# Two in-flight U chunks, one early tile per chunk, and batch 1 of x turned by VectorE, in a conditional low-rank and modulated projection

### What is the reference?

```python
# layer 0: a low-rank residual whose left factor U comes from the condition
U = (cond @ W_dec + b_dec).reshape(B, 513, 30)       # W_dec is 256 x 15390, 15.8 MB
p = einsum('bik,kj->bij', U, V)
x = x + einsum('bsd,bde->bse', x, p[:, :-1]) + p[:, -1][:, None, :]
# layer 1: a modulated and demodulated projection
s = cond @ (affine_w / 16).T + affine_b
d = rsqrt(sum((weight[None] * s[:, None, :]) ** 2, axis=2) + 1e-8)
y = einsum('blc,oc->blo', x * s[:, None, :], weight) * d[:, None, :]
x = x + clip(y + bias, -256, 256)
```

### What does the change do?

- x of batch 0 is asked for once affine_w has landed, no longer with it.
- Chunk q of W_dec is asked for once chunk q - 2 has landed (and chunk 1 once x of batch 0 has landed); before, only the three buffers held it back.
- x of batch 1 is loaded in the quadrant layout of later batches (four transfers of 256 KB) after chunk 2, and VectorE turns it into `xt_early[1]`; before, one transfer of 1024 KB after chunk 3, turned by TensorE, copied out by VectorE.
- x of batch 3 is asked for once that of batch 2 has landed.
- TensorE's order becomes one chunk, one early tile, with the `va` product after tile (0, 3); all of `turn_u` stands after the first of the four input blocks of tile (1, 3), `next_h(2)` after it, then the rest of that tile. Tile (1, 3) is written to `r_ps`, so `turn_u` has two banks instead of three.
- VectorE turns x of batch 2 between the last four additions of b_dec; ScalarE's order follows. In the first step after, tile (2, 1) comes ahead of `next_h(3)`.

```diff
--- before.py
+++ after.py
@@ -84,7 +84,7 @@
         z_blocks = [sb(f"z_blocks{n}", [P, TB, RUN]) for n in range(2)]
 
         w_rows = z_blocks[0][:, :, :].rearrange("p (t n) k -> p t (n k)", t=NT)
-        early_rows = [buf[:, :, :].rearrange("p (t n) k -> p t (n k)", t=NT) for buf in x_blocks]
+        first_rows = x_blocks[0][:, :, :].rearrange("p (t n) k -> p t (n k)", t=NT)
         v_raw = z_blocks[1][:, 0:4, :].rearrange("p n k -> p (n k)")
         v_perm = z_blocks[1][:, 4:8, :].rearrange("p n k -> p (n k)")
         turned = [z_blocks[1][:, 8 + n, :] for n in range(2)]
@@ -107,7 +107,7 @@
         h_ps = pb("h_ps", [P, S])
         y_ps = [pb(f"y_ps{n}", [P, S]) for n in range(2)]
         r_ps = pb("r_ps", [P, S])
-        turn_ps = (*y_ps, r_ps)
+        turn_ps = y_ps
         last_ps = (y_ps[1], r_ps)
 
         cond_loaded = sem("cond_loaded")
@@ -199,7 +199,6 @@
         x_v = x.rearrange("b (n r) (a k) -> b a r n k", r=Q, a=QUADS)
         out_v = out.rearrange("b (n r) (a k) -> b a r n k", r=Q, a=QUADS)
         w_v = weight.rearrange("(t p) c -> p t c", p=P)
-        early_v = x.rearrange("b (t p) c -> b p t c", p=P)
         affine_v = affine_w.rearrange("(x p) m -> p x m", p=P)
         dec_v = w_dec.rearrange("(m p) n -> p m n", p=P)
         dec_blocks = dec_v[:, :, 0:C * K].rearrange("p m (a t h n) -> p m a h t n", a=QUADS, t=CT, n=CHUNK)
@@ -217,7 +216,7 @@
                 step(b, last=b == B - 1)
 
         def early_bank(e, t):
-            return y_ps[1][:, :] if (e, t) == LATE[-1] else xt_ps[:, t, :]
+            return r_ps[:, :] if (e, t) == LATE[-1] else xt_ps[:, t, :]
 
         def store_half(eng, b, m, some_quads):
             part = slice(m * TB // 2, (m + 1) * TB // 2)
@@ -238,7 +237,12 @@
                 for a in range(QUADS):
                     eng.dma_start(x_blocks[b % 2][quads[a], :, :], x_v[b][a]).then_inc(x_loaded[b % 2], 16)
 
+            def chunk_landed(q):
+                eng.wait_ge(dec_loaded[q % DEC_BUFS][MT - 1], 16 * (q // DEC_BUFS + 1))
+
             def load_dec(q):
+                if q >= 2:
+                    chunk_landed(q - 2)
                 if q >= DEC_BUFS:
                     eng.wait_ge(u_made, q - DEC_BUFS + 1)
                 for m in range(MT):
@@ -247,16 +251,19 @@
 
             eng.dma_start(cond_rows[:, :], cond).then_inc(cond_loaded, 16)
             eng.dma_start(affine_rows, affine_v).then_inc(affine_loaded, 16)
-            eng.dma_start(early_rows[0], early_v[0]).then_inc(x_loaded[0], 16)
+            eng.wait_ge(affine_loaded, 16)
+            eng.dma_start(first_rows, x[0].rearrange("(t p) c -> p t c", p=P)).then_inc(x_loaded[0], 16)
             eng.wait_ge(weight_loaded, 16)
             for q in range(CHUNKS):
+                if q == 1:
+                    eng.wait_ge(x_loaded[0], 16)
                 load_dec(q)
-                if q == 3:
-                    eng.dma_start(early_rows[1], early_v[1]).then_inc(x_loaded[1], 16)
-
-            eng.wait_ge(dec_loaded[(CHUNKS - 2) % DEC_BUFS][MT - 1], 16 * ((CHUNKS - 2) // DEC_BUFS + 1))
+                if q == 2:
+                    load_x(1)
+
+            chunk_landed(CHUNKS - 2)
             load_x(EARLY)
-            eng.wait_ge(xt_turned, CT * 2)
+            eng.wait_ge(x_loaded[0], 16 + 16 * QUADS)
             load_x(EARLY + 1)
             for b in range(EARLY + 2, EARLY + 4):
                 eng.wait_ge(xt_turned, CT * (b - 1))
@@ -410,19 +417,19 @@
             keep_early_y(0, 2)
             keep_rows(3)
             keep_early_y(0, 3)
-            keep_rows(4)
             for c in range(CT):
                 split_early_x(1, c)
-            keep_rows(5)
-            keep_early_y(1, 0)
             eng.wait_ge(va_done, 1)
             for e in range(EARLY):
                 for g in range(3):
                     last = eng.activation(va_stat[e][g * GR:(g + 1) * GR, :], h_ps[e * GR:(e + 1) * GR, :],
                                           ACT.Identity)
                 last.then_inc(va_hi_done, 1)
+            keep_rows(4)
+            keep_rows(5)
+            keep_early_y(1, 0)
+            keep_early_y(1, 1)
             keep_rows(6)
-            keep_early_y(1, 1)
             keep_rows(7)
             copy_xt(EARLY, 0)
             keep_early_y(1, 2)
@@ -490,19 +497,20 @@
                                   ALU.subtract)\
                     .then_inc(w_lo_done, 1)
 
-            def keep_early_x(b, c):
-                eng.wait_ge(rows_turned, CT * b + c + 1)
-                eng.tensor_copy(xt_early[b][:, c, :], xt_ps[:, c, :]).then_inc(xt_turned, 1)
+            def keep_first_x(c):
+                eng.wait_ge(rows_turned, c + 1)
+                eng.tensor_copy(xt_early[0][:, c, :], xt_ps[:, c, :]).then_inc(xt_turned, 1)
 
             def turn_x(b, c):
                 if c == 0:
-                    eng.wait_ge(x_loaded[b % 2], 16 + 16 * QUADS * (b // 2))
+                    eng.wait_ge(x_loaded[b % 2], 16 * QUADS * (b // 2 + b % 2) + (16 if b % 2 == 0 else 0))
                 if b in (EARLY, EARLY + 1) and c == 0:
                     eng.wait_ge(u_made, CHUNKS - 1 + b - EARLY)
                 if b >= EARLY + 2:
                     eng.wait_ge(xt_copied, CT * (b - 2 - EARLY) + c + 1)
                     eng.wait_ge(h_done, b - 2 - EARLY + 1)
-                eng.transpose(xt[b % 2][:, c, :].rearrange("p (n r) -> p n r", r=Q), x_blocks[b % 2][:, :, c * Q:(c + 1) * Q])\
+                to = xt_early[b] if b < EARLY else xt[b % 2]
+                eng.transpose(to[:, c, :].rearrange("p (n r) -> p n r", r=Q), x_blocks[b % 2][:, :, c * Q:(c + 1) * Q])\
                     .then_inc(xt_turned, 1)
 
             def split_early_x(b, c):
@@ -548,12 +556,12 @@
             eng.scalar_tensor_tensor(s_tab[:, :, :], turned[0].rearrange("p (c b) -> p c b", c=CT), GAIN,
                                      cols[:, 0:CT].unsqueeze(2).broadcast_to([P, CT, BG]),
                                      ALU.mult, ALU.add).then_inc(s_ready, 1)
-            keep_early_x(0, 0)
-            keep_early_x(0, 1)
+            keep_first_x(0)
+            keep_first_x(1)
             split_early_x(0, 0)
-            keep_early_x(0, 2)
+            keep_first_x(2)
             split_early_x(0, 1)
-            keep_early_x(0, 3)
+            keep_first_x(3)
             split_early_x(0, 2)
             split_early_x(0, 3)
             eng.wait_ge(s_ready, 1)
@@ -589,18 +597,15 @@
                                                     s_tab[:, c, e:e + 1], vt_hi[:, c, ranks].bitcast(fp32),
                                                     ALU.mult, ALU.subtract)
             last.then_inc(vt_lo_done, 1)
-            keep_early_x(1, 0)
+            turn_x(1, 0)
             for c in range(1, CT):
-                keep_early_x(1, c)
+                turn_x(1, c)
                 split_early_x(1, c - 1)
             split_early_x(1, CT - 1)
             for e in range(EARLY):
                 eng.wait_ge(va_hi_done, e + 1)
                 eng.tensor_tensor(va_stat[e][group1, :], h_ps[e * GR:(e + 1) * GR, :],
                                   va_stat[e][group1, :].bitcast(fp32), ALU.subtract).then_inc(va_ready, 1)
-            for c in range(CT):
-                turn_x(EARLY, c)
-
             eng.wait_ge(u_zeroed, 1)
             eng.wait_ge(bdec_loaded, 16 * QUADS)
             for n, k0 in enumerate(range(0, K, KB)):
@@ -608,14 +613,16 @@
                 eng.wait_ge(u_turned, n + 1)
                 eng.tensor_tensor(
                     u_all[:, :, k0:k0 + ranks, :].rearrange("p t k b -> p k t b"),
-                    turn_ps[n % 3][:, 0:ranks * P].rearrange("p (k t b) -> p k t b", k=ranks, t=CT)[:, :, :, 0:B],
+                    turn_ps[n % 2][:, 0:ranks * P].rearrange("p (k t b) -> p k t b", k=ranks, t=CT)[:, :, :, 0:B],
                     bdec_col[:, :, k0:k0 + ranks].rearrange("p t k -> p k t").unsqueeze(3)
                     .broadcast_to([P, ranks, CT, B]), ALU.add).then_inc(u_kept, 1)
+                if n >= U_BANKS - CT:
+                    turn_x(EARLY, n - (U_BANKS - CT))
             stack_h(EARLY)
             for c in range(CT):
+                split_x1(EARLY, c)
+            for c in range(CT):
                 turn_x(EARLY + 1, c)
-            for c in range(CT):
-                split_x1(EARLY, c)
             for c in range(CT):
                 eng.tensor_copy(x1t[EARLY % 2][:, c, :], xt_ps[:, c, :]).then_inc(x1_kept, 1)
             stack_h(EARLY + 1)
@@ -846,12 +853,14 @@
                            stop=True).then_inc(late_rank, 1)
 
             def late_h(e):
+                if e == 0:
+                    eng.wait_ge(early_y_kept, NT * EARLY)
                 if e >= 1:
                     eng.wait_ge(late_x_added, NT * e)
                 product_h(e, r_ps, xt_early[e], late_h_done)
 
-            def main_tile(b, t, bank, cols=slice(0, S), between=None):
-                for c in range(CT):
```

(48 more changed lines are left out.)

### What does the profiler show before the change?

One profiled execution on the slowest core, in us unless ns is written; L12 is line 12 of the kernel. 1 busy time (PEld: TensorE's weight loads), 2 busy tenths in 40 slices (PEclk: granted clock), 3 DMA queues, 4 the chain that ended last, 5 costly groups with the idle time before them and its releaser, 6 DMA issues.

```text
span 277.7 us, 5280 instructions
## 1 busy us (share of the span) xinstructions
PE 256.0 (92%) x1987; PEld 196.1 (71%) x1987; DVE 177.0 (64%) x325; ACT 187.6 (68%) x301; POOL 119.5 (43%) x134
## 2 busy tenths in 40 slices
PE   3589998798979999999999999999999999999990
PEld 2485663564856777778787877777878787878880
DVE  0064420436596776787888887688788888772543
ACT  3172641347458979997979795999797979797430
POOL 4100000003001654567575757456757575847650
PEclk9999999999999999999999999999999999999997
DMA  6999999997743657494858575719994805050975
GB/s 203 300 353 384 388 377 384 384 212 177 154 113 63 128 114 191 94 208 117 190 114 191 119 185 118 187 45 269 231 216 109 195 2 151 2 151 19 244 195 151
DMA packets 75118, 51.57 MB, mean 186 GB/s; under 512 B 3276, under 2 KB 73436, under 8 KB 75092
## 3 DMA queue, kind: packets, MB, share of 16 engines
q1 hardware_dynamic: 72400, 49.31, 66.3%
q10 hardware_dynamic: 2692, 1.92, 2.3%
HBM read 34.44 MB, written 16.78 MB: 184 GB/s over the span
## 4 chain that ended last, share of the span: by engine, by line
PE 78%; DMA 12%; DVE 3%; ACT 2%; issue 1%; SPq 1%; POOLq 0%; ACTq 0%; POOL 0%
PE y_ps L858 19%; PE y_ps L860 18%; PE y_ps L859 18%; PE h_ps L806 5%; DMA dec<-in_L_cond_W_dec_dram 5%; PE xt_ps L829 4%; DMA x_blocks<-in_x_dram 4%; PE xt_ps L774 3%; DMA z_blocks<-in_L_cond_weight_dram 3%; PE y_ps L798 3%; PE xt_ps L858 1%; PE xt_ps L860 1%; PE xt_ps L859 1%; PE r_ps L806 1%; DVE dec L505 1%
## 5 line engine op out<-in xcount | busy, mean ns | idle before, releaser
L858 PE MATMUL y_ps<-xm_hi,w_hi 128*128 128x512 f32 (+1 forms) x228 | 91.2, 400 | 1.5 <-DVE xm_lo L516 1.4
L859 PE MATMUL y_ps<-xm_lo,w_hi 128*128 128x512 f32 (+1 forms) x228 | 89.1, 391 | 0.0
L860 PE MATMUL y_ps<-xm_hi,w_lo 128*128 128x512 f32 (+1 forms) x228 | 89.1, 391 | 0.0
L730 POOL TENSOR_TENSOR y<-y,x1t 128x512 f32<-128x512 f32 x54 | 70.1, 1297 | 8.0
L724 POOL TENSOR_SCALAR y<-y 128x512 f32<-128x512 f32 x54 | 33.3, 616 | 80.3 <-ACT y L374 80.3
L516 DVE SCALAR_TENSOR_TENSOR xm_lo<-xt_ps,s_tab,xm_hi 128x512 fp32r<-128x512 f32 x56 | 40.8, 747 | 38.0 <-ACT xm_hi L441 38.0
L374 ACT ACTIVATE y<-y_ps,cols,d_tab 128x512 f32<-128x512 f32 x55 | 42.5, 780 | 28.9 <-PE y_ps L860 28.5
L858 PEld LDWEIGHTS y_ps<-xm_hi,w_hi 128*128 128x128 f32 x228 | 42.8, 188 | 14.5 <-issue 2.5
L860 PEld LDWEIGHTS y_ps<-xm_hi,w_lo 128*128 128x128 f32 x228 | 42.9, 188 | 9.5
L859 PEld LDWEIGHTS y_ps<-xm_lo,w_hi 128*128 128x128 f32 x228 | 42.9, 188 | 8.5
L537 DVE STREAM_TRANSPOSE z_blocks<-y 128x512 f32<-128x512 f32 x54 | 36.2, 686 | 7.0 <-POOL y L730 6.9
(11 more groups left out here) (122 smaller groups left out, 249.5 us busy)
## 6 DMA issues: line engine op xcount, KB each, us to landing
dec<-in_L_cond_W_dec_dram SPq DMA_DIRECT2D x16, 960.0 KB, 13.4
x_blocks<-in_x_dram SPq DMA_DIRECT2D x56, 256.0 KB, 4.5
out_dram<-z_blocks SPq DMA_DIRECT2D x52, 256.0 KB, 3.9
x_blocks<-in_x_dram SPq DMA_DIRECT2D x2, 1024.0 KB, 12.0
z_blocks<-in_L_cond_weight_dram ACTq DMA_DIRECT2D x1, 1024.0 KB, 8.6
out_dram<-u_rows SPq DMA_DIRECT2D x4, 256.0 KB, 4.2
out_dram<-xt_early SPq DMA_DIRECT2D x4, 256.0 KB, 4.2
y<-in_L_cond_affine_w_dram SPq DMA_DIRECT2D x1, 512.0 KB, 3.7
```

What stands on the lines that cost most here:

```text
L730: eng.tensor_tensor(y[:, t, :], y[:, t, :], x1t[b % 2][:, t, :], ALU.add).then_inc(z_ready, 1)
L858: eng.matmul(bank[:, cols], w_hi[:, c, out_cols], xm_hi[b % 2][:, c, cols], start=c == 0, stop=False)
L859: eng.matmul(bank[:, cols], w_hi[:, c, out_cols], xm_lo[b % 2][:, c, cols], start=False, stop=False)
L860: last = eng.matmul(bank[:, cols], w_lo[:, c, out_cols], xm_hi[b % 2][:, c, cols], start=False, stop=c == CT - 1)
```

### How fast was the old version?

| | before |
|---|---|
| median of three | 279.5 us (278.21 to 281.39) |
| the profiled execution | 279.45 us, span 277.7 us, granted clock 0.994 |
| TensorE matmul busy | 256.0 us, 92% of the span |
| VectorE, ScalarE busy | 177.0 us (64%), 187.6 us (68%) |
| chain that ended last | TensorE 78%, DMA 12%, VectorE 3%, ScalarE 2% |
| moved by DMA | 51.57 MB, mean 186 GB/s |

### What happened to the run time?

Change in run time: +3.1%.

| | before | changed |
|---|---|---|
| median of four executions | 279.53 us (278.21 to 281.39) | 289.0 us (285.87 to 290.83) |
| ratio to before, 95% interval | | 1.0308 [1.0266, 1.035] |
| the profiled execution | 279.45 us, span 277.7 us | 290.83 us, span 289.0 us |
| TensorE matmul busy | 256.0 us (92%) | 259.7 us (90%) |
| mean granted clock of the profiled execution | 0.994 | 0.968 |

The changed kernel is slower by 9.5 us by the medians and by 3.1%, 8.6 us, by the ratio, which leaves out its profiled execution, a slow one beside the other three (285.87 to 289.2 us). So the text also reads the traces of kernels that differ from it little.

What follows compares the result with a forecast made beforehand. The prediction took TensorE to bound the kernel: 3 us from the weight plus 5.8 us from batch 1's turning made 8.8 us, cut to about 6.5 us for U's turning and stream, so 279.5 - 6.5 = 273 us, between 269.5 and 276.5 us.

Steps and rivals of the forecast that it cites:

- Whatever brings the first product with U earlier brings the end earlier by as much: TensorE, busy for 50.00 of 50.00 us from 100 to 150 us: starting that product before 73.43 us shortens the kernel about equally.
- x of batch 1 takes perhaps 2.5 us more of the stream, and TensorE hardly waits: Stream of U: 512-byte rows move slowly, taking perhaps 2.5 us more; the last chunk may land only as TensorE wants it.
- The weight lands 3 us earlier: Start of the kernel: without 1 MB of x beside it, the weight lands near 7 us, not 10.2; gain about 3 us.
- Turning x of batch 1 leaves TensorE, 5.8 us: Ahead of the first product with U: 3.45 + 0.49 us of matmuls and 1.85 us idle leave TensorE, 5.8 us.
- the 8.8 us counted for the weight and the turning: Ahead of the first product with U: earlier weight and batch 1's turning off TensorE, together 8.8 us gained.
- the 6.5 us kept: First product with U: about 6.5 us of gain in all, starting near 67 us, after allowances for U's turning and stream.
- the slower turning of U: Before the first product with U: two banks, VectorE transposes between additions and three blocks ahead give back about 2 us.
- With two chunks in flight the queues run dry at each hand-over: Stream of U, strongest opposing case: about 1.5 us for each of six chunks, last chunk 9 us late, near 282 us.

### Why was the prediction wrong: the last step of the change was not followed through ScalarE's queue?

**The main cause.** The changed kernel took 289.0 us against 279.5 us, ratio 1.0308 [1.0266, 1.035], mainly because of the first step after the early tiles. The change moved `next_h(3)`, the product of batch 3 with U, from behind tile (2,0) to behind tile (2,1). ScalarE runs its instructions in the order written, and there `stack_h(3)`, which copies that product out of its bank, and the copies of the turned x of batch 3 stand ahead of the scaling of tile (2,0). Tile (2,2) needs the bank which that scaling empties, so TensorE stood still for 5.02 us right after the product, and its next matmuls took 0.63 us each in place of 0.39 us. From `next_h(2)` to the first late product it took 33.17 us in place of 26.19 us: 7.0 us. With the old order on TensorE and VectorE alone the kernel took 281.3 us (1.0078), and with nothing changed but that one scaling written ahead of `stack_h(3)` on ScalarE it took 281.8 us (1.0121). By the ratios the whole comes out as 6.4 us lost by this order, 4.9 us lost by the form in which x of batch 1 is fetched, and 2.5 us gained by the rest of the change: 8.8 us, against 8.6 us measured.

**"Whatever brings the first product with U earlier brings the end earlier by as much."** This was the step that failed. It held only if what follows that product stays as it was. The prediction read the 100 to 150 us stretch, where TensorE is always busy, and never walked the changed order of the step at 85 to 100 us; its sum has no term for it. The diff showed the order, and the trace of the kernel before showed its price: ScalarE needed 4.9 us there from the end of `next_h(3)` (84.00 us) to the end of the scaling (88.94 us), and TensorE filled them with tile (2,1) and `add_rank(3)`, waiting only 0.6 us. In the traces the end moves with the first late product instead, which stands 177.7 to 178.1 us ahead of the end in all eight: with both losses taken out it came 3.4 us earlier than before (96.19 against 99.62 us), and the span was 3.5 us shorter (274.2 against 277.7 us).

**"x of batch 1 takes perhaps 2.5 us more of the stream, and TensorE hardly waits."** The mechanism was named, and its size was half of the real one. Asked for in pieces of 512 bytes on 32 partitions, x of batch 1 held the queues while 1.9 MB less went through them from 25 to 35 us: 199 GB/s at a DMA share of 1.10, against 388 GB/s at 1.06 before, a loss of 4.9 us. The price came from a stretch of 161 GB/s at a share of 0.75, about 215 GB/s for busy queues by our estimate; from 30 to 35 us they were busy (1.07) and moved 147 GB/s. Fetched at the same place in rows of 2 KB on 128 partitions (batch 1 then has its elements in the wrong places), the queues moved 380 GB/s and the kernel took 283.5 us (1.0132) in place of 289.0: 4.9 us by the ratios. Piece length and number of partitions changed together, and which of them it is stays open. The stream had no slack for it: in the changed kernel TensorE waited 5.3 us for chunks in place of 1.2 us, and 2.4 and 2.6 us in two kernels that are the same up to the first product with U.

**"The weight lands 3 us earlier."** It landed at 8.46 us in place of 10.24 us, so the term was 1.8 us. The sum left x of batch 0 out of the queues, but it was asked for at 4.67 us, once affine_w had landed, and shared them with the weight from then on. In the profile of the changed kernel even the 1.8 us were lost before the first chunk was multiplied (21.21 against 21.09 us): an idle time of 2.32 us in the turning of x of batch 0, for which the trace names no wait, was followed by matmuls at a lower clock. In the kernels that differ from it little, that first product with a chunk started between 18.7 and 20.1 us, so 1.0 to 2.4 us did remain. What the idle time comes from stays open.

**"Turning x of batch 1 leaves TensorE, 5.8 us."** That work did go, and with both losses taken out the first product with U started at 69.17 us in place of 73.43 us. But 4.3 us is all that stayed of the 8.8 us counted for the weight and the turning, or of the 6.5 us kept after taking off 2 us for the slower turning of U. TensorE waited 1.92 us there for the last of VectorE's four transposes, and the three blocks of the last early tile behind it ran partly at the lower clock (0.63 us for a matmul). With both losses taken out the kernel took 276.8 us, 0.9911 [0.9874, 0.9948] of the kernel before: the gain of the rest of the change is about 2.5 us, not 6.5 us, and it was measured only on a kernel that leaves the elements of batch 1 in the wrong places.

**"With two chunks in flight the queues run dry at each hand-over."** This was given as the way to the slow side, 9 us, and it is not what happened. With the limit of two chunks taken out the kernel took 289.2 us (1.0318 [1.025, 1.0387]), the same within about 0.8%. The direction was slow, for another reason. Nor was the late request of the last chunk a main cause: it was asked for at 58.8 us, over 10 us later than before, and the queues' share fell to between 0.13 and 0.47 from 57 to 60 us, but TensorE waited only 0.36 us for that chunk. With `make_u(4)` moved ahead it was asked for earlier, and the kernel still took 288.6 us (1.0309).

**Do the two losses overlap?** Not that these runs show. They multiply as if separate: 1.0078 x 1.0132 / 1.0308 = 0.991, and the kernel with both taken out measured 0.9911 [0.9874, 0.9948]. One lies ahead of the first product with U, the other behind it.

**The clock.** In the changed kernel the granted clock was 0.66 from 40 to 50 us, after 1.6 to 2.0 us waits for chunks, and 0.81 from 91.8 to 101 us, after the 5.0 us wait; with the old step order the second stretch ran at 1.00. A wait thus costs more than its length: tile (2,2) behind the 5.0 us took 1.4 us longer than before. The Trainium skill, "TensorE: Matmul & The Clock Gate", Part 1 (The HAM clock gate), says that the clock is gated between 2.4 and 1.2 GHz by how busy TensorE has been; the traces here agree, with matmuls of 0.39 us at the one level and 0.63 us at the other.

### What carries over to other kernels?

When an instruction is moved on one engine, look in the trace of before for the chain that leads from it back to that engine: its length is what must stay filled. Follow its result through the written order of the engines that consume it: whatever stands behind that consumer in its queue is delayed too, and if a buffer's release is among it, the first engine waits for its own move. Price a transfer by the rate that the same form of transfer reaches in the trace, and charge it to everything that shares the queues while it runs. A gap in the queues or a late request is a cause only if someone waits for it; the waits of the bottleneck engine bound what it can cost. And compare two kernels by a stretch that repeats well: here the stretch behind the first product with U did, and the one ahead of it varied by 5 us in kernels that are the same there.

### What did the runs show of the hardware?

Four transfers of 256 KB in pieces of 512 bytes, each on 32 partitions, were in flight beside a chunk of U from 30 to 35 us, and the queues moved 147 GB/s at a share of 1.07; with the same bytes fetched as rows of 2 KB on 128 partitions they moved 398 GB/s at a share of 1.05 in that stretch. The Trainium skill, "DMA: Bandwidth & Descriptors", section Specifications, gives 512 B as the smallest transfer for line rate; here the queues ran far below it with pieces of exactly that size among their transfers, and the measurement decides. The experiment changed the length of the pieces and the number of partitions together, so which of the two it is was not told apart.
